# Graph network kernel: cells 10 wide instead of 11, one 500-column product a tile, all cell groups stored in pass 1

**Profile.** The page is one execution under the profiler, slowest core; times in us unless marked ns, Lnnn a source line. Parts: engine busy times, 40 slices in busy tenths (PEclk is TensorE's granted clock), DMA queues, the critical chain, the costliest instruction groups (busy, mean ns, idle before and its releaser), DMA issues.

```text
span 2377.5 us, 29084 instructions
## 1 busy us (share of the span) xinstructions
PE 1631.8 (69%) x10040; PEld 1432.5 (60%) x10041; DVE 1105.6 (47%) x2969; ACT 555.8 (23%) x989; POOL 1147.6 (48%) x1224
## 2 busy tenths in 40 slices
PE   2177777777776777777777794766547778656867
PEld 1156666666665666666666673566546768655757
DVE  4155555555555555555555583702223224121343
ACT  0033333333333333333333352201001011000110
POOL 7655555555555555555555524235454433454441
PEclk8589898889888888888888896877768879777978
DMA  2133333333333334333333332423223435333431
GB/s 77 34 98 111 103 97 98 97 110 101 97 109 97 97 103 113 96 96 109 98 103 102 114 113 61 159 77 121 82 91 121 160 119 173 111 120 104 162 123 56
DMA packets 161683, 250.37 MB, mean 105 GB/s; under 512 B 54899, under 2 KB 128627, under 8 KB 152316
## 3 DMA queue, kind: packets, MB, share of 16 engines
q1 hardware_dynamic: 111516, 173.95, 21.7%
q0 software_dynamic: 38784, 59.65, 10.8%
q10 hardware_dynamic: 11232, 14.85, 2.0%
HBM read 160.45 MB, written 87.88 MB: 104 GB/s over the span
## 4 chain that ended last, share of the span: by engine, by line
PE 49%; another core or an unknown queue 26%; issue 15%; ACT 5%; DVE 3%; ACTq 1%; DVEq 1%; POOL 0%; POOLq 0%
PE ps_hid L669 10%; PE ps_hid L776 7%; PE ps_xt L776 6%; PE ps_xt L703 4%; PE ps_win L873 4%; PE ps_bt L770 3%; PE ps_hid L666 3%; PE ps_xt L641 3%; ACT shared L1009 3%; PE ps_hid L703 1%; ACT large L969 1%; PE ps_hid L748 1%; PE ps_xt L748 1%; ACTq L350 1%
## 5 line engine op out<-in xcount | busy, mean ns | idle before, releaser
L544 POOL DMA_INDIRECT rows<-in_x_nat,idx x782 | 740.1, 946 | 634.6 <-PE ps_xt L641 321.3
L544 POOL DMA_INDIRECT rows<-x1s_table,idx x392 | 369.9, 944 | 490.8 <-DVE acc L1564 313.9
L666 PE MATMUL ps_hid<-b_split,ones_b 128*128 128x384 bf16 x392 | 151.1, 385 | 417.4 <-ACT shared L1009 219.3
L669 PE MATMUL ps_hid<-mats,large 128*128 128x192 f32 x1568 | 393.0, 382 | 0.3 <-issue 0.3
L669 PEld LDWEIGHTS ps_hid<-mats,large 128*128 128x128 f32 x1568 | 334.9, 232 | 26.8 <-issue 9.6
L666 PEld LDWEIGHTS ps_hid<-b_split,ones_b 128*128 128x128 bf16 x392 | 42.4, 108 | 448.4 <-ACT shared L1009 238.7
L969 ACT ACTIVATE large<-ps_hid 128x768 f32<-128x768 f32 x196 | 158.8, 810 | 503.2 <-remote 272.2
L703 PE MATMUL ps_xt<-shared 128*128 128x275 f32 x768 | 220.1, 409 | 15.0 <-issue 8.5
L1349 DVE TENSOR_TENSOR shared<-cell,ps_fix 128x1650 f32<-128x1650 f32 (+3 forms) x136 | 221.3, 1627 | 0.0
L1311 DVE TENSOR_SCALAR ps_fix<-squash 128x8 f32<-128x8 f32 x98 | 16.6, 170 | 412.2 <-issue 297.7
L776 PE MATMUL ps_xt<-large,x_nat 128*96 128x176 f32 (+1 forms) x980 | 172.7, 330 | 36.4 <-issue 36.0
(11 more groups left out here) (192 smaller groups left out, 2119.1 us busy)
## 6 DMA issues: line engine op xcount, KB each, us to landing
b_table<-shared SPq DMA_DIRECT2D x288, 275.0 KB
large<-b_table SPq DMA_DIRECT2D x72, 1100.0 KB
rows<-in_x_nat,idx POOLq DMA_INDIRECT x782
large<-in_edge_t ACTq DMA_DIRECT2D x96, 128.0 KB
rows<-x1s_table,idx POOLq DMA_INDIRECT x398
large<-in_x_t SPq DMA_DIRECT2D x7, 336.0 KB
x_nat<-in_x_nat SPq DMA_DIRECT2D x7, 336.0 KB
out_nodes<-y SPq DMA_DIRECT2D x46, 48.0 KB
```

The lines of the kernel that those rows point to most:

```text
L544: nc.gpsimd.indirect_dma_start(out=rows[slot][:, k, :], out_offset=None, in_=table, in_offset=bass.IndirectOffsetOnAxis(ap=idx[:, TG * g + ...
L666: nc.tensor.matmul(ps_hid[j][:, 0:2 * HC], ones_b[:, :], flat(b1_split[:, :, :]), start=True, stop=False)
L669: mm = nc.tensor.matmul(ps_hid[j][:, HC * q:HC * (q + 1)], feat[u][:, P * m:P * (m + 1)], w1[:, :], start=False, stop=(q == 1))
```

**Timings so far.**

| | before |
|---|---|
| device time, median of 3 runs | 2386.73 us (2381.69 to 2387.81) |
| profiled execution: time; span | 2379.28 us; 2377.5 us |
| mean granted TensorE clock | 0.838 |
| busy: PE, PEld, DVE, ACT, POOL | 1631.8, 1432.5, 1105.6, 555.8, 1147.6 us |
| PE busy, 300 to 1450 us (pass 1) | 832 us of 1150 |
| PE busy, 1500 to 2377 us (pass 2) | 615 us of 877 |
| DMA | 250.37 MB, 105 GB/s mean |

**Task.**

```
# layer 0: gated messages, update net, layer norm
edge_input = concat([x[src], edge_attr])                  # 96 + 32
messages   = gelu(edge_input @ mW1 + mb1) @ mW2 + mb2
gates      = sigmoid(gelu(edge_input @ gW1 + gb1) @ gW2 + gb2)
aggregated = segment_sum(messages * gates, dst)
update     = gelu(concat([x, aggregated]) @ uW1 + ub1) @ uW2 + ub2
x = layernorm(x + layernorm(x + update) * ln_g + ln_b)
# layer 1: a GCN with edge weights
deg  = segment_sum(edge_weight, dst) + 1 ;  dinv = rsqrt(deg)
out  = dinv * segment_sum(dinv[src] * edge_weight * (x @ W)[src], dst) + self loop + b
x = layernorm(x + out)
```

**Modification.** Cells become 10 places wide, so a tile has 49 (padded to 50) x 10 = 500 of them, which one product into one bank makes; two tiles fill a bank pair, and one copy takes both out. Four tiles are made in each of the 96 groups, so 48 groups are stored (in pass 2 none is built), and 50 are gathered. Pass 2 has 26 turns in place of 27: 22 of two loaded groups and 4 of one. The halves loaded are 8 x 250 values wide. The buffer and turn bookkeeping follows, and small tiles of the set-up move into unused room.

```diff
-WD = 11
+WD = 10
-SHAPES = 'P B PP PP B PP PP B PP PP PP B PP PP B PP PP B PP PP PP B PP PP B PP P'.split()
+PAIRS = (1, 1) + 22 * (2,) + (1, 1)
-MADE = (3, 3)
-READY = 3
+MADE = 4
+READY = 2
...
@@ TensorE
-            def tile_cells(i, pair, n, g):
+            def two_cells(i, pair):
                 for m in range(2):
-                    mm = nc.tensor.matmul(ps_pair[pair][:, m, 0:HW], ring_low[:, r, :], ring_place[:, 2 * r + m, :],
+                    r = (2 * i + m) % RING
+                    mm = nc.tensor.matmul(ps_pair[pair][:, m, 0:CELLS], ring_low[:, r, :], flat(ring_place[:, 2 * r:2 * r + 2, :]),
                                           start=True, stop=True)
                 mm.then_inc(s_tile_cells, 1)
...
-            def cells2(q, k):
...
@@ ScalarE
-            def tile_copy(i, pair):
+            def two_copy(i, pair):
                 act.wait_ge(s_tile_cells, i + 1)
                 wait(act, s_stored[i % READY], 16 * (i // READY))
-                nc.scalar.activation(ready_b[i % READY].rearrange("p (m x) -> p m x", m=2),
-                                     ps_pair[pair][:, :, 0:HW], ACT.Copy).then_inc(s_tile_out, 1)
+                nc.scalar.activation(ready_b[i % READY].rearrange("p (h m x) -> p m h x", h=2, m=2),
+                                     ps_pair[pair][:, :, 0:CELLS].rearrange("p m (h x) -> p m h x", h=2), ACT.Copy).then_inc(s_tile_out, 1)
...
@@ pass 1, TensorE: order within a group
                 if building:
-                    tile_cells(FIRST[n], 0, n, g)
+                    two_cells(2 * n, XT)
...
-                    if more and half == 1:
...
-                        tile_cells(FIRST[n] + 1, 0, n, g)
...
                 if building:
                     pe.wait_ge(s_gelu, 2 * g + 2)
-                    tile_cells(FIRST[n + 1] - 1, 1, n, g)
+                    two_cells(2 * n + 1, HID)
```

More of the change, by code:

```diff
@@ L30 @@
 TW = TG * WD
[L31 to L37, removed]
-SHAPES = 'P B PP PP B PP PP B PP PP PP B PP PP B PP PP B PP PP PP B PP PP B PP P'.split()
-KIND = [kind for shape in SHAPES for kind in shape]
-NTURN = len(SHAPES)
+EARLY = (3, 5, 7, 9)
+RUNS = ((0, 1), (10, 1), (12, 7), (20, 3), (24, 1), (26, 1), (28, 1), (30, 1), (32, 1), (34, 1), (36, 1),
+        (39, 2), (42, 1), (44, 1), (46, 1), (48, 1), (50, 1), (52, 1), (54, 1), (57, 1), (59, 2), (62, 1),
+        (64, 1), (66, 1), (68, 1), (70, 1), (72, 1), (74, 1), (76, 1), (78, 1), (80, 1), (82, 1), (86, 1),
+        (88, 1), (90, 3), (94, 1))
+DENSE = [g for first, n in RUNS for g in range(first, first + n)]
+PAIRS = (1, 1) + 22 * (2,) + (1, 1)
+NTURN = len(PAIRS)
 BUFFER = (0, 2, 1)
 NU = len(BUFFER)
[L43 to L49, removed]
+UNITS = [sorted(range(sum(PAIRS[0:q]), sum(PAIRS[0:q + 1])), key=lambda d: BUFFER[d % NU]) for q in range(NTURN)]
 NE = len(EARLY)
@@ L54 @@
 GATHERED = list(EARLY) + [g for g in range(NG) if g not in DENSE and g not in EARLY]
-DT0 = len(SITES) * TG
-DT = DT0 + NE * TG
 CELL_AT = 2
 BATCHES = NG - CELL_AT
-MADE = (3, 3)
-FIRST = [sum(MADE[m % len(MADE)] for m in range(n)) for n in range(BATCHES + 1)]
-MOST = max(MADE)
-READY = 3
-SPILLS = [len(range(r, FIRST[BATCHES], READY)) for r in range(READY)]
+MADE = 4
+TWOS = MADE // 2 * BATCHES
+READY = 2
+SPILLS = [len(range(r, TWOS, READY)) for r in range(READY)]
 CELLS = 2 * HW
-EARLY_IN = {BUILT[0]: (0, 1), BUILT[1]: (2, 3)}
-TAKES = (0, 1, 3, 3, 3, 3, 2, 2, 1, 2, 0, 3, 1, 1, 2, 2, 3, 3, 2, 1, 1, 3, 1, 2, 3, 3, 3)
+EARLY_IN = {1: (0, 1), 3: (2, 3)}
+EARLY_TURN = list(EARLY_IN)
+TAKES = (0, 1, 4) + 21 * (2,) + (1, 2)
 HOTS = 6
@@ L102 @@
 TURNS2, PLACE, PARTS = second_pass()
-assert FIRST[BATCHES] == len(STORED) * TG and set(MADE) == {3} and not set(EARLY) & set(SITES)
+assert len(DENSE) * TG == 2 * TWOS and sum(PAIRS) == len(DENSE) and not set(EARLY) & set(DENSE)
+assert all(b - a == 2 for a, b in zip(EARLY, EARLY[1:]))
 assert all(a + b <= HOTS for a, b in zip(TAKES, TAKES[1:]))
-assert len(KIND) == len(DENSE) and FIRST_BUILT == 1 and len(TURNS2[0]) == 1
-assert max(len(turn) + len(EARLY_IN.get(q, ())) for q, turn in enumerate(TURNS2)) <= MAX_TURN and TAKES[BUILT[1]] > 0
+assert max(len(turn) + len(EARLY_IN.get(q, ())) for q, turn in enumerate(TURNS2)) <= MAX_TURN
 assert ND + ED == P and NB == TURNS and SLOTS % 2 == 0 and LEFT == 2
@@ L170, in gnn_kernel @@
         EDGES = 2 * (GE + TG * HC + TG * VC)
-        large = sb("large", [P, NU * UNIT])
-        assert EDGES + NP <= NU * UNIT and EDGES <= 2 * UNIT
+        large = sb("large", [P, max(NU * UNIT, EDGES + NP)])
+        assert EDGES <= 2 * UNIT
         x_t = large[0:ND + 1, EDGES:EDGES + NP]
@@ L176, in gnn_kernel @@
         dinv = sb("dinv", [P, NB])
+        spare = x1b[:, :, :].rearrange("p b c -> p (b c)")
+        win_i = spare[:, 5 * NT + 2 * NG + HC:5 * NT + 2 * NG + HC + NW].bitcast(i32)
+        before, lo_all = [spare[:, 5 * NT + NG * i:5 * NT + NG * (i + 1)] for i in range(2)]
+        b1_hi = spare[0:3, 5 * NT + 2 * NG:5 * NT + 2 * NG + HC].bitcast(bf16).rearrange("p (k c) -> p k c", k=2)
         acc1 = sb("acc1", [VC, AW])
@@ L199, in gnn_kernel @@
         early_part_of = {e: part for part, q in enumerate(EARLY_IN) for e in EARLY_IN[q]}
-        ready_b = [shared[:, RING * (CELLS + P) + CELLS * i:RING * (CELLS + P) + CELLS * (i + 1)] for i in range(READY)]
+        ready_b = [shared[:, READY_AT + 2 * CELLS * i:READY_AT + 2 * CELLS * (i + 1)] for i in range(READY)]
+        y = shared[:, PAST_EARLY:PAST_EARLY + 3 * ND].rearrange("p (m c) -> p m c", m=3)
+        sum_cols = shared[0:ND, PAST_EARLY + 3 * ND:PAST_EARLY + 3 * ND + 2 * TW]
         hot = [sb(f"hot{u}", [P, TG, W]) for u in range(2)]
@@ L207, in gnn_kernel @@
         lo8 = sb("lo8", [NG, TG])
-        hi8 = sb("hi8", [NG, TG])
-        lies = sb("lies", [NG, TG])
-        over = sb("over", [NG, 1])
+        hi8, lies = [shared[0:NG, 4496 + TG * i:4496 + TG * (i + 1)] for i in range(2)]
+        over = shared[0:NG, 4512:4513]
         chosen = shared[0:NG, 4200:4200 + NG]
-        is_dense = sb("is_dense", [NG, 1])
-        spread8 = shared[0:NG, 3160:3160 + DT]
+        is_dense = shared[0:NG, 4513:4514]
+        spread8 = shared[0:NG, 3160:3160 + NT].rearrange("p (g k) -> p g k", k=TG)
         node8 = shared[0:NG, 4300:4300 + TW].rearrange("p (k j) -> p k j", k=TG)
         node_of = sb("node_of", [TW, NG])
-        src_low = sb("src_low", [P, DT])
-        cell = sb("cell", [P, DT, 2])
-        sum_cols = sb("sum_cols", [ND, 2 * TW])
+        src_low = dst_i[:, :].bitcast(fp32)
+        src_early = sb("src_early", [P, NE * TG])
+        cell = sb("cell", [P, NT, 2])
+        cell_early = sb("cell_early", [P, NE * TG])
         far_rel = sb("far_rel", [P, TG])
         far_hot = shared[:, 3520:3520 + TG * W].rearrange("p (k w) -> p k w", k=TG)
-        agg_t = sb("agg_t", [ND, 3 * P])
-        h = sb("h", [P, LAST + 1, ND])
+        agg_t = sb("agg_t", [ND, 2 * P])
+        h = sb("h", [P, LAST, ND])
         h_g = sb("h_g", [P, LAST, ND])
@@ L247, in gnn_kernel @@
         ps_pair = [psum_pair("ps_xt"), psum_pair("ps_hid")]
-        ps_xt = [ps_pair[0][:, k, :] for k in range(2)]
-        ps_hid = [ps_pair[1][:, k, :] for k in range(2)]
+        ps_xt, ps_hid = [[pair[:, k, :] for k in range(2)] for pair in ps_pair]
+        XT, HID = range(2)
         ps_win = psum("ps_win")
@@ L256, in gnn_kernel @@
         gate_ps = [ps_fix[:, HW + ND + TG * u:HW + ND + TG * (u + 1)] for u in range(2)]
+        tile_low_ps = [bank[:, 0:NT // 2] for bank in (ps_bt, ps_win)]
+        node_ps = ps_bt[0:TW, NT // 2:NT // 2 + NG]
         weight_ps = ps_fix[:, HW:HW + TG * WCH]
@@ L408, in slot_of, with early_sum @@
             return (i + LEFT) % SLOTS
[L410 to L416, removed]
         def last_sums():
-            return ps_pair[read_before(NTURN) % 2][0:ND, 0, 0:W]
+            return ps_hid[0][0:ND, 0:W]
+        def early_sum(e):
+            return ps_hid[0][0:TW, ND * (e % 2):ND * (e % 2 + 1)]
         def gathered_place(i, col):
@@ L469, in load @@
             def load(d, h):
-                if d < len(KIND) and KIND[d] == "P":
-                    p, half = STORED.index(d), slice(TG * HW * h, TG * HW * (h + 1))
-                    sp.dma_start(unit_b[d % NU][:, half], b_table[P * p:P * (p + 1), half]).then_inc(s_loaded[d % NU][h], 16)
+                if d < len(DENSE):
+                    half = slice(TG * HW * h, TG * HW * (h + 1))
+                    sp.dma_start(unit_b[d % NU][:, half], b_table[P * d:P * (d + 1), half]).then_inc(s_loaded[d % NU][h], 16)
             def outputs(q):
@@ L487, in end1 @@
                             nodes(c)
-                    for i in range(FIRST[n], FIRST[n + 1]):
-                        p, k = i // TG, i % TG
+                    for i in range(MADE // 2 * n, MADE // 2 * (n + 1)):
+                        p, k = 2 * i // TG, 2 * i % TG
                         sp.wait_ge(s_tile_out, i + 1)
```

(103 more changed lines are left out.)

233 lines of the change are left out of this document (69 added, 164 removed).

**Outcome.** The edit saved 4.8% of the run time.

The changed kernel takes 2268.21 us (median of 10 runs, 2258.04 to 2276.8) against 2382.67 us before (10 runs): a ratio of 0.9519, 95% interval 0.9496 to 0.9541, 114 us faster. The profiled executions have spans of 2255.6 us and 2377.5 us; this one pair differs by 121.9 us, 7 us more than the medians, so its stretches are good to a few us.

A forecast was written before the change was run, and what follows sets the result against it. TensorE was taken to set the pace in both passes, with idle gaps in pass 1. Plus 25 us (pass 1), minus 90 us (pass 2) and plus 15 us (loads) made minus 50 us: 2337 us, range 2265 to 2410.

The forecast's parts named there:

- 75 us shorter in net: Pass 2: minus 90 us from tiles, sums, gathered groups and idle time, against plus 15 us for more loads.
- the 64 tiles of cells that were built there: Pass 2: building these tiles, 0.91 us each, goes away: minus 58 us.
- The sums over loaded groups: Pass 2: 22 paired turns at 0.165 us a record and four single turns at 0.105 us: minus 22 us.
- The idle time before the sums: Pass 2: three gathered groups fewer and a share of 126 us of idle time: minus 10 us.
- the loads: Pass 2: 48 loads in place of 36, with no built turn between to hide them: plus 15 us.
- pass 1, plus 25 us: Pass 1: longer products add 58 us of TensorE time over 96 groups, gaps absorbing somewhat over half: plus 25 us.
- The way to the other side: Pass 1 pays all 58 us, pass 2's idle time before the sums grows 45 us: 2400 us; slower had 0.26.

**Why the prediction fell short.**

The forecast was 50 us faster, 2337 us; measured were 114 us, 2268 us, just inside the range and more than twice the effect.

**The main cause, forecast and shown.** Pass 2 was to become 75 us shorter in net, chiefly because the 64 tiles of cells that were built there are gone. It became 79.4 us shorter (884.6 to 805.2 us). With 128 products of 275 columns, what those 64 tiles cost TensorE, put back alone, the kernel took 2329.38 us, 61 us more, and pass 2 871.0 us. The forecast had priced them at 58 us, though their two rows before hold 75.9 us of busy time (38.0 and 37.9). Put back, they were paid in full although TensorE stood idle for 241 us of pass 2.

**A term of pass 2 that was mis-sized, and hidden by another.** The sums over loaded groups were to cost 22 us less, on narrower products in fewer turns. They cost 17 us more: 419.5 us (172.7, 164.2 and 82.6) became 436.8 us. The single turns came out as forecast, 0.105 us a record; the paired turns took 0.184 us (395.8 us in 2156 records) in place of 0.165. The forecast had scaled 0.181 us, a mean over paired and single turns; the paired ones alone took 0.191 us before. The idle time before the sums rose from 126.7 to 154.7 us, 28 us where the loads were to cost 15. That the net came out within 5 us is in part luck: the errors were made good by waits that went with the built groups, as TensorE's idle time over the whole of pass 2 fell by 22.7 us.

**The step that failed: pass 1, plus 25 us.** The forecast took TensorE's idle time in pass 1 for gaps that would absorb part of the longer products, but leave some of their price to pay. From group 10 to group 88 the kernel became 39.7 us shorter instead, 14.00 for 14.51 us a group. The price of the products on TensorE was not the main error: with the gathers of pass 1 replaced by plain loads, the changed kernel does take 0.85 us a group more than the kernel before (9.90 against 9.05 us; forecast 0.6). The error was to treat the gaps as slack that costs only its own length. They come with GpSimd's gathers, as the same replacement shows, and the work right behind them can run at TensorE's lower clock. Once in two groups GpSimd pauses, with no gather under way, until TensorE has done half a group's first-layer products and the transposes that free the row buffers. In the kernel before, TensorE started on these 39 times of 39 at a granted clock of 0.50, after 5.2 us of idling, and the pause took 7.53 us. In the changed kernel its longer products lasted further into the standstill, and 22 times of 39 it had idled 2.9 us and still had a clock of 1.00; those pauses took 5.72 us. Over all 39 the mean fell to 6.61 us, which is 36 of the 39.7 us.

Each 500-column product split into two of 250, with nothing else altered, took the gain away: 39 of 39 starts were at the lower clock again (0.52), a group took 0.59 us more, and the kernel 2326.79 us, 59 us more. Without the gathers, at a clock of 1.00 throughout, the same split cost nothing (9.88 against 9.90 us). More copies and stores did not matter: split into four of each, a group took 14.005 us against 13.996. What stays open is why TensorE's products reach far enough in 22 pauses and not in the other 17, and how much of that is owed to the hand-overs of finished cells from TensorE to ScalarE, which fell from three to two a group; no run put the third back.

**The way to the other side** that the forecast named was that all 58 us of the longer products in pass 1 would be paid and pass 2's idle time grow with the loads, to 2400 us. The idle time before the sums did grow, by 28 us, but pass 1 became shorter instead of paying.

**What to carry to other kernels.**

Before pricing a change by the busy time of an engine that also stands idle, find what makes it idle: here one run with the gathers replaced showed that 4.1 of 14.0 us a group hung on them, and that the sign of the change in that pass hung on them too. Then look at what the engine does right after the gap: on TensorE the same records took 0.81 us at a granted clock of 1.00 and 1.49 us at 0.50. Longer products that shorten the gap can pay for themselves: the cells' products took TensorE 65.8 us more in pass 1, and the pass became shorter. And idle time is no proof of slack: the 128 products put back into pass 2 cost 61 us, though TensorE idles there for 241 us.

**What the runs showed of the hardware.**

Not expected: beside a stream of gathers issued by GpSimd, engines that have nothing to do with them can come nearly to a halt. It is seen at its plainest in the set-up of the kernel before, where GpSimd issues gathers back to back, one each 1.25 us. The timeline of VectorE there:

```profile
37.69 0.18 DVE L1224 TENSOR_TENSOR h<-dst_i,ps_bt 128x32 f32<-128x32 int32 x1
37.79 0.27 DVE L1226 TENSOR_SCALAR h_g<-idx 128x32 int32<-128x32 int32 x1
...
52.03 0.18 DVE L1226 TENSOR_SCALAR h_g<-idx 128x32 int32<-128x32 int32 x1 [1.22 <-issue]
53.42 0.18 DVE L1227 TENSOR_SCALAR h<-idx 128x32 int32<-128x32 int32 x1 [1.21 <-issue]
54.82 0.19 DVE L1224 TENSOR_TENSOR h<-dst_i,ps_bt 128x32 f32<-128x32 int32 x1 [1.22 <-issue]
```

Operations of 0.18 us, which wait for nothing that the profile shows, first follow each other every 0.09 us and then, a little later, mostly every 1.4 us. The gathers run at the same pace in both parts, so the slow pace does not begin with them at once. TensorE's sums in pass 2 show like steps of 0.7, 1.4 and 2.1 us, and not beside every gather. Two stretches of pass 2 of the kernel before, both with gathers:

```profile
1840.50:1856.00 15.50, 8.32 (x26) 5.51 (x27) 0.00 (x0) 0.00 (x0) 7.54 (x8) 0.66 0.39 151
1860.00:1868.00 8.00, 8.00 (x57) 8.00 (x56) 1.08 (x5) 0.00 (x0) 5.51 (x6) 1.00 0.67 228
```

In the first, with eight gathers, TensorE is busy 8.32 of 15.5 us; in the second, with six, all the time. With plain loads issued by SyncE in place of the gathers of pass 1, the changed kernel took 354 us less (1914.35 against 2268.21 us). What in a gather holds the other engines, and when, the profile does not name, and no run here shows it. By the Trainium skill, "DMA: Bandwidth & Descriptors", section "SWDGE vs HWDGE vs iDMA", descriptors of DMAs issued from GpSimd, direct and indirect, are computed there in software, and those of SyncE and ScalarE are made by hardware; no run here shows how the descriptors were made. A plain load issued by GpSimd would tell the issuing engine apart from the indirect addressing; it was not tried.
